# Early image-strip loads of a two-part convolution kernel: split in halves, begun half a channel sooner, with the sign tables held elsewhere

**Trace summary.** One profiled execution on the slowest core, in us unless ns is written; L12 is line 12 of the kernel. 1 busy time (PEld: TensorE's weight loads), 2 busy tenths in 40 slices (PEclk: granted clock), 3 DMA queues, 4 the chain that ended last, 5 costly groups with the idle time before them and its releaser, 6 DMA issues.

```text
span 603.2 us, 8078 instructions; the slowest of 8 cores (593.1 to 603.2 us)
## 1 busy us (share of the span) xinstructions
PE 527.9 (88%) x2914; PEld 237.5 (39%) x2914; DVE 504.3 (84%) x584; ACT 410.9 (68%) x453; POOL 130.9 (22%) x69
## 2 busy tenths in 40 slices
PE   0009999999999999999999999489999999998996
PEld 0003343334443434444344443135555555444453
DVE  3779999889999899998889874389888878876894
ACT  0036776787877686877868783399888756767770
POOL 1305234434425243444444310000000000000000
PEclk9999999999999999999999999779999999999999
DMA  8995999999999999985578999999999999999966
GB/s 220 312 260 143 307 269 286 247 267 249 274 223 268 255 251 285 217 225 131 152 176 191 262 241 233 245 290 271 319 335 333 332 329 330 346 334 316 337 223 216
DMA packets 112270, 158.32 MB, mean 262 GB/s; under 512 B 6511, under 2 KB 85231, under 8 KB 112231
## 3 DMA queue, kind: packets, MB, share of 16 engines
q1 hardware_dynamic: 39298, 91.75, 56.0%
q10 hardware_dynamic: 72933, 66.06, 37.5%
HBM read 74.82 MB, written 67.11 MB: 235 GB/s over the span
## 4 chain that ended last, share of the span: by engine, by line
PE 36%; DMA 34%; DVE 18%; SPq 5%; issue 3%; ACT 3%; DVEq 0%; ACTq 0%
PE acc L473 24%; DMA x<-y 13%; PE acc L489 6%; DVE halves L850 6%; DMA mixed<-y 6%; DMA x<-in_xb 5%; DMA y<-yst 4%; DVE xbn L769 3%; PE acc L554 3%; DMA halves_y<-y 3%; DVE yst L863 3%; DMA sides<-halves 3%; SPq L294 2%; DMA mixed<-mixed 2%; SPq L350 2%
## 5 line engine op out<-in xcount | busy, mean ns | idle before, releaser
L473 PE MATMUL acc<-halves,both_weights 128*128 128x512 f16 x1152 | 262.5, 384 | 7.9 <-DVE both_weights L843 5.6
L554 PE MATMUL acc<-x,sign 128*128 128x512 f16 x584 | 177.1, 385 | 13.1 <-ACT x L703 6.6
L473 PEld LDWEIGHTS acc<-halves,both_weights 128*128 128x128 f16 x1152 | 109.0, 98 | 155.9 <-issue 26.9
L850 DVE SCALAR_TENSOR_TENSOR halves<-x,gain,halves 128x1040 f16<-128x1040 f32 x64 | 95.5, 1493 | 16.1 <-ACT halves L601 15.9
L922 DVE TENSOR_TENSOR x<-halves,x 128x2048 f16<-128x2048 f32 (+2 forms) x39 | 83.9, 2153 | 20.6 <-ACT x L682 20.3
L435 POOL TENSOR_TENSOR mixed<-x 128x1040 f32<-128x1040 f32 x32 | 64.6, 2018 | 154.5 <-DVE halves L850 144.5
L863 DVE SCALAR_TENSOR_TENSOR yst<-acc,unscale,halves_y 128x1024 f32<-128x1024 f32 x64 | 81.6, 1277 | 12.8 <-DMA y<-yst 11.7
L769 DVE BATCH_NORM_STATS2 xbn<-x 128x6 f32<-128x508 f32 (+1 forms) x128 | 79.1, 669 | 15.5 <-DMA x<-in_xb 15.2
L618 ACT ACTIVATE square_buf<-yst,unlevel 128x1024 f16<-128x1024 f32 x64 | 72.8, 1137 | 27.5 <-DVE yst L863 27.5
L435 POOL TENSOR_TENSOR x<-x 128x1040 f32<-128x1040 f32 x32 | 65.9, 2060 | 65.0 <-DVE halves L850 56.3
L609 ACT ACTIVATE halves_y<-acc,level,unscale 128x1024 f32<-128x1024 f32 x32 | 38.5, 1203 | 60.4 <-PE acc L491 34.2
(11 more groups left out here) (97 smaller groups left out, 440.0 us busy)
## 6 DMA issues: line engine op xcount, KB each, us to landing
y<-yst ACTq DMA_DIRECT2D x31, 1024.0 KB, 9.6
x<-in_xb SPq DMA_DIRECT2D x56, 520.0 KB, 7.2
y<-yst ACTq DMA_DIRECT2D x21, 896.0 KB, 11.4
x<-y SPq DMA_DIRECT2D x31, 448.0 KB
sides<-halves SPq DMA_DIRECT2D x96, 130.0 KB, 5.7
x<-y SPq DMA_DIRECT2D x18, 512.0 KB, 11.2
y<-spare_out ACTq DMA_DIRECT2D x7, 896.0 KB, 11.8
y<-both_weights ACTq DMA_DIRECT2D x6, 896.0 KB, 10.7
```

The costliest lines, as they stand in the source:

```text
L473: mm = nc.tensor.matmul(sums(part)[:, a:a + 4, :], wt[k % 2][:, w:w + P], part_rows(src[r])[:, a:a + 4, j:j + J_OUT], start=starts and j = ...
L554: mm = nc.tensor.matmul(out, wt, src[:, c0 + tap - 1:c1 + tap - 1, 1:1 + J_OUT], start=first, stop=last)
L850: nc.vector.scalar_tensor_tensor(out=part_rows(lo[m % RING]), in0=part_source(n, part), scalar=gain[g % 2][:], in1=part_rows(hi[m % RING]) ...
```

**Old kernel.**

| what | value |
|---|---|
| time, median of 3 runs | 601.43 us (601.09 to 602.38) |
| span of the profiled execution, slowest core | 603.2 us |
| spans of the 8 cores | 593.1 to 603.2 us |
| granted TensorE clock, mean, by core | 0.985 to 0.994 |
| TensorE busy | 527.9 us (88%) |
| VectorE busy | 504.3 us (84%) |
| ScalarE busy | 410.9 us (68%) |
| bytes moved | 158.32 MB, mean 262 GB/s |

**Computes.**

```python
def _gn(v, G=4, eps=1e-5):            # v: (B, C, H, W)
    g = v.reshape(B_, G, C_ // G, H_, W_)
    m = jnp.mean(g, axis=(2, 3, 4), keepdims=True)
    s = jnp.var(g, axis=(2, 3, 4), keepdims=True)
    return ((g - m) / jnp.sqrt(s + eps)).reshape(v.shape)

# layer 0: depthwise 13x13, reflect padding
x = x + conv_depthwise(pad_reflect(_gn(x), 6), L0_conv_w)
# layer 1: 8 -> 8 channels, 3x3, edge padding, weights sign(w) * mean(|w|) per output channel
x = x + conv(pad_edge(_gn(x), 1), binarize(L1_conv_weight)) + L1_conv_bias
return x
```

**Patch.** The load of one channel into one bank (8 windows) can now be split by windows into a low half (windows 0 to 3) and a high half (windows 4 to 7). The low half of a bank is loaded once the first two tiles of the channel that lay there have been split, the high half once the last two have. Bank 1 begins at step 62 where it began at 76, bank 0 at step 74 where it began at 84; channel 6 of both banks is loaded at steps 86 and 87 where it was at 90 and 91; channel 7 stays at step 92. The tables `b1f` and `pos`, from which the sign table is made, lie in `spare_out` where they lay in `xs[2]`, and the early loads no longer wait for the sign table. The bytes loaded are the same.

```diff
-        yout = [both_weights[:, 0:2 * UC].bitcast(F32), sb("spare_out", [P, UC])[:]]
+        spare_out = sb("spare_out", [P, UC])
+        yout = [both_weights[:, 0:2 * UC].bitcast(F32), spare_out[:]]
...
-        b1f, pos = [xs[2][:, n * NB1:(n + 1) * NB1] for n in range(2)]
+        b1f, pos = [spare_out[:, n * NB1:(n + 1) * NB1] for n in range(2)]
...
             if u < EARLY_U:
-                return first_loaded[u // (EARLY_U // 2)], 16 * C
+                bank = 1 if u >= EARLY_U // 2 else 0
+                return first_loaded[bank], 16 * (C + NCH - GROUP_CH - bank)
...
-            def load_channel(bank, c):
-
-                q = (c * (H + Y1_GAP) + EARLY_U * STEP * bank) * W
-                src = bass.AP(y1.tensor, y1.offset + q, [[W, WIN], [STEP * W, EARLY_U], [1, W]])
-                dst = xs[2 * bank][c::C, 0:EARLY_U // 2 * UC].rearrange("q (w e) -> q w e", w=EARLY_U)
+            def load_windows(bank, c, w0, w1):
+
+                q = (c * (H + Y1_GAP) + STEP * (EARLY_U * bank + w0)) * W
+                src = bass.AP(y1.tensor, y1.offset + q, [[W, WIN], [STEP * W, w1 - w0], [1, W]])
+                dst = xs[2 * bank][c::C, w0 * W:w1 * W].rearrange("q (w e) -> q w e", w=w1 - w0)
                 sp.dma_start(dst, src).then_inc(first_loaded[bank], 16)
...
-            EARLY = {PARTS * (CHUNKS - TILES) - 2 * LEAD + m: (1, m) for m in range(NCH - GROUP_CH)}
-            EARLY |= {PARTS * (CHUNKS - TILES) + m: (0, m) for m in range(NCH - GROUP_CH)}
+            LOW, HIGH, WHOLE = (0, EARLY_U // 2), (EARLY_U // 2, EARLY_U), (0, EARLY_U)
+            FREE = [PARTS * (SIGNS_CHUNK + TILES // 2 * n) - LEAD for n in range(-1, 3)]
+            EARLY = {FREE[0] + c: (1, c, LOW) for c in range(NCH - 3)}
+            EARLY |= {FREE[1] + c: (1, c, HIGH) for c in range(NCH - 3)}
+            EARLY |= {FREE[1] + NCH - 3: (1, NCH - 3, WHOLE)}
+            EARLY |= {FREE[2] + c: (0, c, LOW) for c in range(NCH - GROUP_CH)}
+            EARLY |= {FREE[3] + c: (0, c, HIGH) for c in range(NCH - GROUP_CH)}
+            EARLY |= {FREE[3] + NCH - GROUP_CH + n: (bank, NCH - GROUP_CH, WHOLE) for n, bank in enumerate((1, 0))}
             LATE = PARTS * CHUNKS - LEAD
-            EARLY |= {LATE - 2: (0, NCH - 2), LATE - 1: (1, NCH - 2)}
...
                 if m in EARLY:
 
-                    bank, c = EARLY[m]
-                    sp.wait_ge(signs_ready, 1)
+                    bank, c, wins = EARLY[m]
                     sp.wait_ge(*tile_stored(TILES * c))
-                    load_channel(bank, c)
+                    load_windows(bank, c, *wins)
                 if m == LATE:
 
                     sp.wait_ge(*tile_stored(CHUNKS - TILES))
                     for bank in range(2):
-                        load_channel(bank, NCH - 1)
+                        load_windows(bank, NCH - 1, *WHOLE)
```

**Outcome.** Run time went down by 1.1%.

| | before | changed |
|---|---|---|
| median, same chip, 7 runs each | 601.43 us | 594.21 us (593.0 to 596.79) |
| ratio to the kernel before | 1 | 0.9894, 95% interval 0.9873 to 0.9916 |
| span of the profiled slowest core | 603.2 us | 591.7 us |
| spans of the 8 cores | 593.1 to 603.2 us | 587.1 to 591.7 us |

The change is faster by 1.06%, about 6.4 us of 601.4. A second set of runs, beside the experiments, gave a ratio of 0.9923 (0.9897 to 0.9950). The forecast was 597.6 us, a gain of 3.8. In some executions the cores of one die show a lower granted clock: ratios and means over executions leave these out, medians do not.

What follows compares the result with a forecast made beforehand. The prediction took DMA transfers as the limit where the change acts. Gains of 3.2 and 1.1 us sum to 4.3 us; less half a microsecond for new queueing, this gives 597.6 us, between 594.8 and 600.2 in 8 of 10 cases.

Steps and rivals of the forecast that it cites:

- The limit and the hand-over: Near the change of parts: DMA engines full from 340 to 360 us (share 1.09), late strips and finish costing 4.3 us.
- 4.3 us come back: At the change of parts: 3.2 us from no strip wait after the tables, 1.1 us from tables made sooner.
- An allowance of 0.5 us for new queueing in the first part: Middle of the first part: half a microsecond set against the 4.3 us gain for new queueing.
- The way to a slower kernel that the forecast named: 250 to 300 us: earlier strips crowd stores and copies, stalling over 4.3 us; about 603 us; slower by over 0.2%: 0.08.
- TensorE is busy 60.00 of 60 us from 410 to 470 us, so an earlier start should carry through to the end: Second part: TensorE has no idle time in that window, so the 4.3 us won earlier should last to the end.
- the sum: Whole kernel: 3.2 us of strip waits and 1.1 us of earlier tables, 4.3 us together.

**Why the forecast had the direction right and the size too small.**

**The limit and the hand-over: right on the core it was read from.** The forecast held that the transfers are the limit near 340 to 383 us, that a late tile store (24.3 us) holds up channel 7's strips and the first finish of the last chunk, and that 4.3 us come back on the profiled core. On that core (core 6) the time from the last product of the first part to the first convolution went from 10.99 us to 6.74, that is 4.25 us. Over all 8 cores, however, it went from 8.7 to 6.7 us: the profiled core had the worst hand-over, and cores 2 and 4 had waited 0.0 and 0.3 us for the strips.

**An allowance of 0.5 us for new queueing in the first part: not needed.** TensorE and VectorE in 272 to 288 us are unchanged, and the first part ended 1.9 us earlier in the mean (380.9 for 382.8), not later. Of these 1.9 us, about 1.3 come from core 2 alone (390.0 to 379.2, over 8 cores): before, VectorE's finish had waited 10.3 us there for a store, and TensorE 5.2 us for the finish. The way to a slower kernel that the forecast named, a stalled first part, exists all the same: with bank 0 (the strips of units 0 to 3) and channel 6 moved as in the change but bank 1 (units 4 to 7) left at its old steps, the first part ended at 386.5 us and the kernel took 600.22 us, as long as the kernel before (ratio 1.0004).

**The step that failed: "TensorE is busy 60.00 of 60 us from 410 to 470 us, so an earlier start should carry through to the end", taken as all there is.** That window is true and ends too soon. From 485 us on TensorE of the same core was idle for 6.45 of 90 us, behind ScalarE, which waited 25.2 us for copies of rows that two units share, with the DMA engines at 0.95 to 0.98; after the change it was idle for 0.55 us (5.3 and 0.5 us in the mean of the cores). The second part was not bound by TensorE alone. In the profiled executions it became 5.8 us shorter (207.2 to 201.4 us in the mean of the cores), a term that the sum did not have and that is larger there than the hand-over. Its transfers started behind: the loads of unit 20 were issued 62.3 us after the first convolution before and 57.4 us after the change, in the mean of the cores. That this lag, left by transfers still queued, is what made the second part long is argued from these timelines; no run changed it alone.

**Main cause of the measured outcome.** The change is 1.06% faster (ratio 0.9894) because loads that were issued when the DMA engines were full (share 1.09 from 340 to 360 us), up to the change of parts, are issued sooner, the first of them where the engines were half idle (0.52 from 272 to 288 us before, 0.75 to 0.83 after). What counts is the pair of moves. Bank 0 and channel 6 early without bank 1: second part 201.5 us, first part 5.6 us later than in the changed kernel, nothing won (ratio 1.0004). Bank 1 early without them: second part 207.7 us, first part undisturbed (its end at 382.2 us for 382.8), nothing won (604.75 us, ratio 1.0014). Both: 201.4 us and 380.9 us. The old steps with halves and moved tables gave 604.85 us (1.0016), so the size of the transfers and the place of the tables bring nothing by themselves. Holding back the loads of unit 8, the first unit outside the two banks, to the end of the first part left the time unchanged (ratio 0.9922 against 0.9923).

**The numbers.** Forecast 597.6 us with a range of 594.8 to 600.2; the median was 594.21 us, 0.6 us below the lower end. By the ratio to the kernel before, 0.9894 of 601.43, it is 595.1 us.

**What stays open.** How the gain divides among the three terms. In the profiled pair they add up to 9.8 us in the mean of the cores. In a second set of runs, over all executions, the mean over the cores went from 594.4 to 590.0 us, 4.4 us in all; if the hand-over and the first part gave their 3.9 us there too, little is left for the second part, and the kernel before was not profiled there. The second part also differs between executions of the same kernel: 201.4 us in one profile of the changed kernel and 204.0 in another with the same 62.7 MB left, the latter from the longest of six executions. How much a megabyte costs late, against early, was not measured either: 2 MB of unused reads at steps 83 to 90 gave a ratio of 0.9951 and the same reads well before 0.9926, with intervals that overlap and second parts of 205.8 and 205.7 us.

**What to carry to other kernels.**

Where a part of a kernel has nearly as much to transfer as to compute, ask how far its transfers are behind when it starts: a lag there need not be made up (here 4.9 us of it were left 60 us later), and it costs more than the gap shows. Read the late windows of such a part for idle time of the busy engine before taking the first ones for all of them, and the terms on all cores before taking the slowest for typical. Prefetches that follow one another are to be moved together, the earlier ones to make room and the later ones to use it; here each of them alone showed no gain.

**What the runs showed of the hardware that I had not expected.**

A DMA issue is not always short: with transfers queued, two loads on the SyncE queue took 13.49 us to issue on core 6 (13.5 to 17.2 us by core before, 8.4 to 10.7 us after the change), where another such pair took 1.16 us, and everything behind it in program order waits. And the same megabyte store took 24.6 us in the crowd and 6.8 us after the change (core 6; DMA share from 340 to 360 us 1.09 and 0.93): a small relief of full DMA engines shortened these transfers by far more than the share fell.
